# Attention heads summed in a PSUM bank, and a scan that reads its second input from PSUM

**Trace summary.** The page is one execution under the profiler, slowest core; times in us unless marked ns, Lnnn a source line. Parts: engine busy times, 40 slices in busy tenths (PEclk is TensorE's granted clock), DMA queues, the critical chain, the costliest instruction groups (busy, mean ns, idle before and its releaser), DMA issues.

```text
span 336.9 us, 6148 instructions
## 1 busy us (share of the span) xinstructions
PE 288.6 (86%) x1689; PEld 225.1 (67%) x1689; DVE 228.6 (68%) x634; ACT 188.7 (56%) x428; POOL 211.4 (63%) x248
## 2 busy tenths in 40 slices
...
GB/s 194 318 266 410 406 314 2 2 0 1 0 2 0 0 19 47 0 2 1 2 93 134 3 81 126 18 87 140 109 106 114 157 157 181 204 189 91 122 158 94
DMA packets 24258, 36.63 MB, mean 109 GB/s; under 512 B 3630, under 2 KB 14226, under 8 KB 24098
## 3 DMA queue, kind: packets, MB, share of 16 engines
...
...
## 4 chain that ended last, share of the span: by engine, by line
PE 47%; DVE 19%; issue 12%; POOL 7%; ACT 6%; DMA 6%; SPq 1%; DVEq 0%; ACTq 0%; POOLq 0%
PE ps L899 9%; PE ps L918 7%; DVE acc L1129 6%; PE ps L738 5%; POOL x_rows L647 4%; PE ps L679 4%; PE ps L862 3%; PE ps L800 3%; PE ps L680 3%; PE ps L681 3%; DVE st_h L1235 2%; DMA xs<-x_rows 2%; DVE o_t L1217 2%; PE ps L734 2%; PE ps L685 2%
## 5 line engine op out<-in xcount | busy, mean ns | idle before, releaser
L656 POOL DMA_INDIRECT y_rows<-b_y,xs x39 | 38.7, 993 | 31.9 <-ACT b_y L1097 27.9
L1089 ACT ACTIVATE b_g<-ps,par 128x128 f32<-128x128 f32 x156 | 44.5, 369 | 15.1 <-PE ps L899 15.1
L599 POOL TENSOR_TENSOR o_t<-o_t,grow 128x512 f32<-128x512 f32 x32 | 43.6, 1372 | 8.4 <-DVE o_t L1123 8.4
L1129 DVE SCALAR_TENSOR_TENSOR acc<-o_t,rs_h,acc 128x128 f32<-128x128 f32 x128 | 47.9, 435 | 0.8 <-DVE acc L1129 0.5
L1123 DVE TENSOR_TENSOR b_yb<-ps,bdn 128x128 f32<-128x128 f32 x39 | 11.3, 291 | 49.5 <-PE ps L918 49.3
L1217 DVE TENSOR_TENSOR_SCAN o_t<-a_t,b_t 128x512 f32<-128x512 f32 x32 | 42.8, 1348 | 2.2 <-ACT b_t L1016 1.8
L918 PE MATMUL ps<-e_dn,b_g 128*128 x312 | 41.6, 277 | 0.7 <-ACT bx L954 0.7
L899 PE MATMUL ps<-bx,w_raw 128*128 128x128 f32 x312 | 41.9, 277 | 0.1
L738 PE MATMUL ps<-w_nat,o_t 128*128 128x128 f32 x256 | 39.0, 298 | 2.0 <-DVE o_t L1217 1.9
L918 PEld LDWEIGHTS ps<-e_dn,b_g 128*128 128x128 f32 x312 | 38.4, 192 | 1.8 <-issue 1.6
L738 PEld LDWEIGHTS ps<-w_nat,o_t 128*128 128x128 f32 x256 | 32.6, 199 | 10.2 <-issue 6.7
...
## 6 DMA issues: line engine op xcount, KB each, us to landing
...
e_dn<-native SPq DMA_DIRECT2D x1, 2048.0 KB, 11.6
...
```

Of the source, the lines that this page charges most:

```text
L599: nc.gpsimd.tensor_tensor(out=tokens(gains[:, i % HG, :]), in0=tokens(outs[:, i % HO, :]), in1=grow[:, h:h + 1, :].to_broadcast([P, T, P]) ...
L656: nc.gpsimd.indirect_dma_start(out=y_rows, out_offset=bass.IndirectOffsetOnAxis(ap=xs[:, s % XS, E:E + 1].bitcast(u32), axis=0), in_=b_y[: ...
L1089: nc.scalar.activation(b_g[:, s % 2, tile(j)], u_bank(s)[:, tile(j)], ACT.Gelu_apprx_tanh, bias=par[:, bass.ds(e * F + (FC_B + F + j), 1)] ...
L1129: return nc.vector.scalar_tensor_tensor(out=dst, in0=a, scalar=s, in1=b, op0=op0, op1=op1)
```

**Starting point.**

- time, median of 3 runs: 338.61 us (335.89 to 338.7)
- time of the profiled execution: 338.83 us
- its span in the profile: 336.9 us
- mean granted clock of TensorE: 0.96 of full speed
- busy: PE, DVE, ACT, POOL: 288.6 us (86%), 228.6 us (68%), 188.7 us (56%), 211.4 us (63%)
- chain of work that ended last, by engine: PE 47%, DVE 19%, issue 12%, POOL 7%, ACT 6%, DMA 6%
- DVE, scan of a_t and b_t, 32 of them: 42.8 us, mean 1348 ns
- ACT, copy of pb with bias into b_t, 32 of them: 22.0 us, mean 688 ns
- POOL, gain product, 32 of them: 43.6 us, mean 1372 ns
- DVE, product with Dx, 32 of them: 21.6 us, mean 676 ns

**Reference program.**

```python
a = jnp.tanh(jnp.einsum('ble,hde->blhd', emb, Wa_w) + Wa_b)
bg = jnp.einsum('ble,hde->blhd', emb, Wb_w) + Wb_b
def step(h, ab):
    at, bt = ab
    h = at * h + bt
    return (h, h)
_, hs = jax.lax.scan(step, h0, (aT, bT))
Dx = emb @ D_w.T + D_b
out = (jnp.einsum('blhd,hkd->blhk', hs, C_w) + C_b) * Dx[:, :, None, :]
out = _ln(out, hn_g, hn_b)
sum_heads = (Dx + jnp.einsum('h,blhd->bld', head_w, out)) / nH
z = sum_heads @ Wout_w.T + Wout_b
u = z + _ln(z, norm_g, norm_b)
```

**Patch.** The sum over heads is kept in the PSUM bank pt: the first head's instructions read Dx from SBUF and write pt, the next ones read and write pt, the last ones write `acc`. The division by 8 moves into ACT's copy of the total, and the scaled copy of Dx into `acc` is gone. The bank pc alone now takes the C products and Dx's transposes. The scan reads its second input from pb; the bias of that gate is added by a product of 16 partitions ahead of the three gate products, and the copy on ScalarE is gone with its tile's two buffers as a stage. `z` keeps its centred values in its bank. The order of the steps is another one throughout.

```diff
--- before.py
+++ after.py
@@ -88,50 +88,50 @@
 ORDER = steps_of("""
-    x_stats:0 bias_sum x_norm:0 weights:0 weights:1 x_turn:0 weights:2 head_rows selectors gate_a:0:0 gate_b:0:0 dx:0
-    gain_rows weights:3 weights:4 gate_a:0:1 gate_b:0:1 dx_turn:0 out:0:0 gate_a:0:2 turn:0:0 x_stats:1 gate_b:0:2
-    out:0:1 gate_a:0:3 gate_b:0:3 gate_a:0:4 out:0:2 turn:0:1 turn:0:2 h_var:0:0 gate_a:0:5 gate_b:0:4 out:0:3
...
+    x_stats:0 head_rows x_norm:0 weights:0 weights:1 x_turn:0 weights:2 weights:3 selectors gate_a:0:0 gate_b:0:0
+    gain_rows dx:0 gate_a:0:1 dx_turn:0 weights:4 gate_b:0:1 out:0:0 gate_a:0:2 turn:0:0 x_stats:1 gate_b:0:2 out:0:1
+    gate_a:0:3 gate_b:0:3 out:0:2 gate_a:0:4 turn:0:1 turn:0:2 h_var:0:0 gate_b:0:4 out:0:3 turn:0:3 gate_a:0:5
...
@@ -170,12 +170,11 @@
         slot_no = sb("slot_no", [P, X, X])
         hsel = sb("hsel", [P, P], f32r)
         grow = sb("grow", [P, H, P])
-        hw8 = sb("hw8", [P, H])
-        cb_hi = sb("cb_hi", [2 * H, P], f32r)
-        cb_lo = sb("cb_lo", [2 * H, P])
-        cb = sb("cb", [2 * H, P], f32r)
+        cb_hi = sb("cb_hi", [2 * H, 2, P], f32r)
+        cb_lo = sb("cb_lo", [2 * H, 2, P])
+        cb = sb("cb", [2 * H, 2, P], f32r)
         cb_m = sb("cb_m", [2 * H, 2])
-        twice = sb("twice", [P, 2 * H])
+        twice = sb("twice", [P, 2, 2 * H])
         hpick = sb("hpick", [2 * H, H], f32r)
         hw = sb("hw", [P, H])
         early = sb("early", [P, 1])
@@ -302,8 +301,8 @@
         s_two = sem("s_two")
         s_grow, s_cbm, s_cb, dt_mm, dt_sb, gained, accd, st_mm, sT_sb = (sem(n) for n in (
             "s_grow", "s_cbm", "s_cb", "dt_mm", "dt_sb", "gained", "accd", "st_mm", "sT_sb"))
-        xh, xt_mm, xt_hi, xt_lo, dx_mm, dx_sb, acc_sb, a_mm, a_sb, b_mm, b_sb, scan, c_mm, o_sb, o_bn = (
-            sem(n) for n in ("xh", "xt_mm", "xt_hi", "xt_lo", "dx_mm", "dx_sb", "acc_sb", "a_mm", "a_sb", "b_mm", "b_sb",
+        xh, xt_mm, xt_hi, xt_lo, dx_mm, dx_sb, a_mm, a_sb, b_mm, scan, c_mm, o_sb, o_bn = (
+            sem(n) for n in ("xh", "xt_mm", "xt_hi", "xt_lo", "dx_mm", "dx_sb", "a_mm", "a_sb", "b_mm", 
                              "scan", "c_mm", "o_sb", "o_bn"))
         rq_sb, rq_mm, rt_sb, z_mm, u_sb, ut_mm, ut_sb, ut_lo = (
             sem(n) for n in ("rq_sb", "rq_mm", "rt_sb", "z_mm", "u_sb",
@@ -373,7 +372,7 @@
             return last_bank(c, 1)[:, T * X:(2 * T + 1) * X]
 
         def o_bank_of(i):
-            return (pc, pt)[i % 2]
+            return pc
 
         def part_of(h):
             return next(k for k, (h0, h1) in enumerate(PARTS) if h0 <= h < h1)
@@ -674,9 +673,9 @@
 
         @block.tensor
         def _(pe):
-            def mm3(dst, name, x_hi, x_lo):
+            def mm3(dst, name, x_hi, x_lo, opened=False):
                 w = BLOCK_AT[name]
-                nc.tensor.matmul(dst, w_hi[:, w, :], x_hi, start=True, stop=False)
+                nc.tensor.matmul(dst, w_hi[:, w, :], x_hi, start=not opened, stop=False)
                 nc.tensor.matmul(dst, w_lo[:, w, :], x_hi, start=False, stop=False)
                 return nc.tensor.matmul(dst, w_hi[:, w, :], x_lo, start=False, stop=True)
 
@@ -687,7 +686,7 @@
 
             def x_turn(c):
                 pe.wait_ge(xh, c + 1)
-                wait(pe, b_sb, c * H)
+                wait(pe, scan, c * H)
                 transposes(pb, lambda t: xn[:, t, :]).then_inc(xt_mm, 1)
 
             def dx_product(c):
@@ -713,26 +712,28 @@
                 if h == 0:
                     pe.wait_ge(xt_lo, c + 1)
                 else:
-                    pe.wait_ge(b_sb, c * H + h)
-                mm3(pb[:, :], ("b", h, 0), xT_hi[:, :], xT_lo[:, :]).then_inc(b_mm, 1)
+                    pe.wait_ge(scan, c * H + h)
+                if c == 0 and h == 0:
+                    pe.wait_ge(s_cb, 2)
+                nc.tensor.matmul(pb[:, :], cb[:, 1, :], hpick[:, h:h + 1].to_broadcast([2 * H, L]), start=True, stop=False)
+                mm3(pb[:, :], ("b", h, 0), xT_hi[:, :], xT_lo[:, :], opened=True).then_inc(b_mm, 1)
 
             def dx_turn(c):
                 pe.wait_ge(dx_sb, c + 1)
                 wait(pe, o_sb, c * H)
-                transposes(pt, lambda t: dxd[:, tile(t)]).then_inc(dt_mm, 1)
+                transposes(pc, lambda t: dxd[:, tile(t)]).then_inc(dt_mm, 1)
 
             def head_out(c, h):
                 i = c * H + h
                 if i == 0:
                     pe.wait_ge(s_nat, 16)
                     pe.wait_ge(s_cb, 2)
-                if h == 1:
-                    pe.wait_ge(acc_sb, c + 1)
+                if h == 0:
                     pe.wait_ge(dt_sb, c + 1)
-                wait(pe, o_sb, i - 1)
+                wait(pe, o_sb, i)
                 dst = o_bank_of(i)
                 nc.tensor.matmul(tokens(dst[:, :]), hpick[:, h:h + 1].to_broadcast([2 * H, P]),
-                                 cb[:, :].unsqueeze(1).to_broadcast([2 * H, T, P]), start=True, stop=False)
+                                 cb[:, 0:1, :].to_broadcast([2 * H, T, P]), start=True, stop=False)
                 pe.wait_ge(scan, i + 1)
                 for t in range(T):
                     last = nc.tensor.matmul(dst[:, tile(t)], states[:, i % HS, tile(t)],
@@ -743,7 +744,7 @@
                 pe.wait_ge(rq_sb, (c + 1) * HP)
                 if c == B - 1:
                     pe.wait_ge(a_sb, B * H)
-                    pe.wait_ge(b_sb, B * H)
+                    pe.wait_ge(scan, B * H)
                 else:
                     wait(pe, at_n, c)
                 transposes(bank(c, 0), lambda t: rq[:, t, :]).then_inc(rq_mm, 1)
@@ -904,7 +905,7 @@
                 if s == 0:
                     pe.wait_ge(s_dn, 2 * 16)
                 if late(s):
-                    pe.wait_ge(o_sb, B * H)
+                    pe.wait_ge(accd, B * H)
                     pe.wait_ge(by_b, s - 1)
                 else:
                     wait(pe, by_b, s)
@@ -924,7 +925,9 @@
 
             def head_rows():
                 pe.wait_ge(s_two, 1)
-                nc.tensor.transpose(p_s[0:2 * H, 0:P], twice[:, :], ident()).then_inc(s_cbm, 1)
+                for k in range(2):
+                    last = nc.tensor.transpose(p_s[0:2 * H, tile(k)], twice[:, k, :], ident())
+                last.then_inc(s_cbm, 1)
 
             def fin_add(c):
 
@@ -1002,18 +1005,14 @@
             def dx_turn(c):
                 act.wait_ge(dt_mm, c + 1)
                 wait(act, o_sb, (c - 1) * H)
-                copy(dx[:, c % 2, :], pt[:, :]).then_inc(dt_sb, 1)
-                wait(act, st_mm, c - 1)
-                nc.scalar.activation(acc[:, c % 2, :], pt[:, :], ACT.Copy, scale=1.0 / H).then_inc(acc_sb, 1)
+                if c > 1:
+                    act.wait_ge(accd, (c - 2) * H + 1)
+                copy(dx[:, c % 2, :], pc[:, :]).then_inc(dt_sb, 1)
 
             def gate_a(c, h):
                 act.wait_ge(a_mm, c * H + h + 1)
                 wait(act, scan, c * H + h - 1)
                 nc.scalar.activation(a_t[:, h % 2, :], pa[:, :], ACT.Tanh, bias=col(WA_B + h)).then_inc(a_sb, 1)
-
-            def gate_b(c, h):
-                act.wait_ge(b_mm, c * H + h + 1)
-                nc.scalar.activation(b_t[:, h % 2, :], pb[:, :], ACT.Identity, bias=col(WB_B + h)).then_inc(b_sb, 1)
 
             def h_turn(c):
                 act.wait_ge(rq_mm, c + 1)
@@ -1026,7 +1025,8 @@
                 wait(act, z_mm, c)
                 if c == 0:
                     act.wait_ge(s_bias, 1)
-                nc.scalar.activation(sT, bank(c, 1)[:, :], ACT.Identity, bias=dx8_b[:, :]).then_inc(sT_sb, 1)
+                nc.scalar.activation(sT, bank(c, 1)[:, :], ACT.Identity, bias=dx8_b[:, :],
+                                     scale=1.0 / H).then_inc(sT_sb, 1)
 
             def u_turn(c):
                 act.wait_ge(ut_mm, c + 1)
@@ -1106,7 +1106,7 @@
             act.wait_ge(s_con, 3 * 16)
             run({"weights": weights_hi, "x_norm": x_norm, "attention": attention, "x1_norm": x1_norm, "b_turn": b_turn,
                  "x_turn": x_turn, "dx": dx_start, "dx_turn": dx_turn, "total": total, "gate_a": gate_a,
-                 "gate_b": gate_b, "h_turn": h_turn, "u_turn": u_turn, "ffn_up": ffn_up, "x1_turn": x1_turn,
+                 "h_turn": h_turn, "u_turn": u_turn, "ffn_up": ffn_up, "x1_turn": x1_turn,
                  "x2_split": x2_split, "rank": rank, "sh_up": sh_up, "sh_down": sh_down, "b_up": b_up, "b_down": b_down,
                  "fin_out": fin_out})
 
@@ -1142,30 +1142,32 @@
                 v_ts(dx8_b[:, :], dx8_b[:, :], 1.0 / H, None, ALU.mult, ALU.bypass).then_inc(s_bias, 1)
 
             def gain_rows():
-                link(v_ts(hw8[:, :], hw[:, :], 1.0 / H, None, ALU.mult, ALU.bypass))
+                dve.wait_ge(s_con, 3 * 16)
                 dve.wait_ge(s_grow, 16)
-                v_tt(grow[:, :, :], grow[:, :, :], hw8[:, :].unsqueeze(2).to_broadcast([P, H, P]),
```

(83 more changed lines are left out.)

7 lines of the change are left out of this document (added).

**After the run.** The edit cost 2.9% of the run time.

| | time (us) | ratio to the kernel before |
|---|---|---|
| before | 337.56, median of 4 (335.89 to 338.7) | 1 |
| after | 353.06, median of 4 (345.28 to 362.73) | 1.0286 (1.0221 to 1.035) |

The change made the kernel slower by 2.9%.

What follows compares the result with a forecast made beforehand. The prediction took DVE as the fullest engine while the heads run, with PE close behind and bounding the routed experts. It counted 8 of some 20 us of DVE savings: 338.6 - 8, about 331 us, range 322 to 340 us.

Steps and rivals of the forecast that it cites:

- DVE is the fullest engine where the change acts: While the heads run, DVE was read as fullest: 27.89 and 29.62 us busy in two windows of 30 us.
- waiting for GpSimd stretches the instructions with SBUF operands: On DVE, excess time was read as GpSimd waits: head sums 11.6 us, `tok` 4.5 us, scans 4.4 us.
- 8 of these 20 us shorten the end: Of some 20 us of DVE time saved, 8 were counted, since PE follows closely and bounds the routed experts.
- PE gains 32 products at a pitch of 0.23 us, 7.4 us, which mostly fit into its gaps: On PE, the 32 added short bias products were to cost 7.4 us, mostly within its gaps.
- PE's busy time overstates its load: PE's 512-column products start 0.23 us apart though shown as 0.40 us, so its 25.96 and 28.18 us busy overstate it.
- The way to slower: Gate products wait for the scan's bank, idling DVE 0.6 us per head: 6 us added, 344 us; slower chance 0.16.

**Why the prediction was wrong.**

**The main cause.** The kernel became slower because the bias of the second gate costs PE 0.6 us per head as a product of 16 partitions, in a stage where PE has no time to give. In the first heads, at full clock, a head takes 3.51 us with this product and 2.90 us without it; 32 x 0.6 is 19 us, and with the 32 products left out (and the bias with them) the kernel took 328.8 us, where the changed kernel took 345.3 and 349.2 us in its two shortest executions (a ratio of 0.971 to the kernel before in place of 1.029, or 19.5 us). What makes them dear is the step from 128 partitions to 16 and back: widened to 128 partitions with zero rows, the same 32 products take 0.23 us each and the kernel took 334.5 us, 1.1% less than before the change.

**DVE is the fullest engine where the change acts, and waiting for GpSimd stretches the instructions with SBUF operands: right as far as the traces show it.** The head sum went from 47.9 us of DVE time to 26.9 + 7.0 + 4.4 = 38.3 us, 9.6 us less where 11.6 were forecast. The scans went from 42.8 to 39.0 us, 3.8 where 4.4 were forecast, and all 32 now lie between 1200 and 1221 ns. The normalised sum `tok` went from 8.0 to 3.3 us, 4.7 where 4.5 were forecast. Together 18.1 us came, and 20.5 us were forecast; the whole busy time of DVE fell by less, 13.4 us. That the excess is a wait for GpSimd is seen in the trace of the kernel before, where four head sums take 4.43 us while GpSimd runs three gain products, and 1.12 us at 132.06 us, with GpSimd only issuing transfers:

```profile
133.51 3.76 POOL L599 TENSOR_TENSOR o_t<-o_t,grow 128x512 f32<-128x512 f32 x3
...
133.78 4.43 DVE L1129 SCALAR_TENSOR_TENSOR acc<-o_t,rs_h,acc 128x128 f32<-128x128 f32 x4
```

The Trainium skill says on "SBUF — State Buffer", in "SBUF: two separate sides", that a DVE instruction with two SBUF inputs and a GpSimd instruction that reads SBUF take turns at a shared pair of ports and that the loser is fully blocked. The trace agrees: the form with two SBUF inputs that is left reaches 2109 ns, and those with one input in a bank end at 356 ns. No run took the gain products off GpSimd.

**8 of these 20 us shorten the end: near the mark without the products, but in part by luck.** With the short products left out and all else as changed, the kernel is 2.9% faster than before, 9.8 us, and the products laid a cost of twice that on top. But the 9.8 us are the difference of two larger things that the forecast did not work out: the new order of steps alone made the kernel before 16 us slower (354.3 us), and with that order in place the changes to the head sum and the scan, without the products, took 25.5 us off again (328.8 us). What they save with the old order of steps was not measured.

**PE gains 32 products at a pitch of 0.23 us, 7.4 us, which mostly fit into its gaps: wrong, and this is the step that failed.** The term measured 19 us, 2.6 times as much, and in the changed kernel nearly all of it reached the end. The same products put alone into the kernel before lengthened it by 8.6 us (347.0 us), so even there more reached the end than the 7.4 us of the forecast, which were to fit into gaps for the most part. The price of 0.23 us was read from products of 128 partitions that follow one another. The kernel before already had the very form that is added, the bias product of C, and its PE timeline shows its price:

```profile
29.95 0.39 PE L681 MATMUL ps<-xT_lo,w_hi 128*128 128x512 f32 x1
30.27 0.50 PE L734 MATMUL ps<-cb,hpick 16*128 16x512 f32 x1
30.70 1.16 PE L738 MATMUL ps<-w_nat,o_t 128*128 128x128 f32 x8
```

It starts 0.32 us after its predecessor and holds off its successor for 0.43 us, so two pitches of 0.23 us became 0.75. The groups of before said the same: 8.2 us of idle time in front of the weight loads of these 32 products, 7.1 of them with nothing that PE is shown to wait for.

**PE's busy time overstates its load: half right, and misleading.** The durations shown for neighbours do overlap, but the busy time counts the overlap once, and it left little room in the early heads: from 26.4 to 37.5 us PE was busy for 10.06 of 11.1 us before the change and for all 11.1 after it, DVE for 10.25 and then 8.62. An engine close behind the fullest one is the next limit, and a change that unloads the one and loads the other has to be summed on both.

**The way to slower was given as each gate product waiting until the scan has left its bank: not the cause.** The DVE idle time that it forecast did come (20.1 us ahead of the scans, against 2.2), but no product of PE is shown waiting for a scan in the trace after the change. DVE was waiting for a full PE: every scan with more than 0.2 us of idle time in front of it starts within 0.1 us of the end of its third gate product. With the products left out and the bank still held, that idle time is 3.3 us. With the copy on ScalarE put back as well, so that the bank is free earlier, the kernel took 335.2 us, 6.4 us more than without the copy. Only with the old list of steps did PE wait for the scan, 10.8 us, and that kernel took 377.6 us. The 344 us given for this way lie near the 345.3 us of the shortest execution by chance: its sum took 13 us off as saved, where the forecast itself counts 8, and with 8 it comes to 350 us.

**The new order of steps was given no term.** That was a gap in the sum, as the list alone costs the kernel before 16 us (354.3 us). It does not make the changed kernel slow: with the list kept, leaving the products out or widening them brings it to 328.8 and 334.5 us, both under the kernel before, and with the old list put back it took 364.2 to 382.8 us, against 345.3 to 362.7 us with the new one. A list of steps belongs to the kernel that it was made for. How much a list made for the true price of the short product would save was not tried.
